# A chunked recurrence on TensorE: the order of its half-height matmuls, and where the key products are made and masked

**Trace summary.** One profiled execution on the slowest core, in us unless ns is written; L12 is line 12 of the kernel. 1 busy time (PEld: TensorE's weight loads), 2 busy tenths in 40 slices (PEclk: granted clock), 3 DMA queues, 4 the chain that ended last, 5 costly groups with the idle time before them and its releaser, 6 DMA issues. The chain is left out here.

```text
span 4247.5 us, 74998 instructions
## 1 busy us (share of the span) xinstructions
PE 3856.6 (91%) x22716; PEld 2497.3 (59%) x22716; DVE 3074.7 (72%) x5474; ACT 2793.3 (66%) x5888; POOL 397.8 (9%) x516
## 2 busy tenths in 40 slices
PE   7996599999997699899999999999999999998465
PEld 4554488888886577655555555555555555555455
DVE  2222566666566667689989989998998999898645
ACT  2232645555553466588888888888888888886132
POOL 0000111111111000000000000000000000000757
PEclk9887699999997599999999999999999999998577
DMA  6331100000001200020000000000000000000232
GB/s 72 39 39 27 24 1 0 0 0 0 0 0 30 62 13 1 8 84 4 5 0 5 9 0 4 5 5 0 4 5 0 4 4 5 0 0 14 71 81 65
DMA packets 207459, 73.41 MB, mean 17 GB/s; under 512 B 191201, under 2 KB 199905, under 8 KB 207361
## 3 DMA queue, kind: packets, MB, share of 16 engines
q1 hardware_dynamic: 200128, 61.20, 7.7%
q0 software_dynamic: 7232, 10.95, 0.8%
HBM read 36.42 MB, written 29.33 MB: 15 GB/s over the span
## 5 line engine op out<-in xcount | busy, mean ns | idle before, releaser
L2039 DVE TENSOR_TENSOR D_El<-D_E,D_Eh 128x896 f16<-128x896 f32 x1372 | 1498.3, 1092 | 216.3 <-ACT D_E L2024 192.7
L2024 ACT ACTIVATE D_E<-D_pS 128x896 f32<-128x896 f32 x1372 | 1241.3, 916 | 0.1
L2023 ACT ACTIVATE D_Eh<-D_pS 128x896 f16<-128x896 f32 x686 | 629.0, 917 | 212.6 <-PE D_pO L2001 207.9
L1983 PE MATMUL D_pS<-D_qhi,Fhl 128*128 128x448 f16 x2744 | 744.3, 353 | 5.3 <-DMA D_qlo<-Fhl 5.3
L2001 PE MATMUL D_pO<-D_Eh,ftok 128*128 128x448 f16 x2744 | 743.2, 352 | 1.4 <-DVE D_El L2039 1.4
L1983 PE MATMUL D_pS<-D_qlo,Fhl 128*128 128x448 f16 x2744 | 744.1, 353 | 0.0
L2001 PE MATMUL D_pO<-D_El,ftok 128*128 128x448 f16 x2744 | 743.1, 352 | 0.0
L2037 DVE CAST D_Eh<-D_E 128x896 f16<-128x896 f32 x686 | 425.3, 620 | 0.0
L1983 PEld LDWEIGHTS D_pS<-D_qhi,Fhl 128*128 (+1 forms) x2744 | 268.6, 98 | 256.6 <-DMA D_qlo<-Fhl 5.6
L2001 PEld LDWEIGHTS D_pO<-D_Eh,ftok 128*128 (+1 forms) x2744 | 266.3, 98 | 258.4 <-DVE D_El L2039 8.3
L1983 PEld LDWEIGHTS D_pS<-D_qlo,Fhl 128*128 (+1 forms) x2744 | 268.8, 98 | 251.3 <-issue 1.3
(11 more groups left out here) (338 smaller groups left out, 5015.5 us busy)
## 6 DMA issues: line engine op xcount, KB each, us to landing
expert_rows<-D_zeros SPq DMA_DIRECT2D x32, 265.4 KB
A_xa<-in_x SPq DMA_DIRECT2D x8, 784.0 KB, 14.3
A_xb<-in_x SPq DMA_DIRECT2D x8, 784.0 KB, 14.1
E_rest<-expert_rows SPq DMA_DIRECT2D x24, 146.0 KB
h_tokens<-A_hst SPq DMA_DIRECT2D x28, 112.0 KB
B_hin<-h_tokens SPq DMA_DIRECT2D x28, 112.0 KB, 2.7
O_hin<-h_tokens SPq DMA_DIRECT2D x28, 112.0 KB, 2.6
h_rwkv<-O_ho SPq DMA_DIRECT2D x28, 112.0 KB, 2.5
```

Of the source, the lines that this page charges most:

```text
L1983: m = pe.matmul(pS[:, r % 3, half, 0:QH], keys, q[:, b % 2, half * QH:half * QH + QH], start=(q is qhi), stop=(q is qlo))
L2023: act.activation(Eh[:, r % 3], pS[:, r % 3, :, 0:QH], ACT.Exp, scale=1.0 / (FS * FS))
L2024: act.activation(E[:, r % 3], pS[:, r % 3, :, 0:QH], ACT.Exp, scale=1.0 / (FS * FS), accum_out=den[:, bass.ds(b * U + n, 1)]).then_inc(s_E, 1)
L2039: dve.tensor_tensor(El[:, r % 3], E[:, r % 3], Eh[:, r % 3], ALU.subtract).then_inc(s_lo, 1)
```

**Timings so far.**

| what | value |
|---|---|
| median of 3 runs | 4249.15 us (4221.9 to 4261.51) |
| the profiled execution, its own time | 4249.32 us |
| its span | 4247.5 us |
| its mean granted TensorE clock | 0.928 of full speed |
| PE busy | 3856.6 us, 91% of the span, 22716 matmuls |
| DVE busy | 3074.7 us, 72% |
| ACT busy | 2793.3 us, 66% |
| POOL busy | 397.8 us, 9% |

**Reference program.**

```python
def step(S, inp):
    r_t, dec_t, k_t, v_t, kk_t, a_t = inp
    b_t = kk_t * a_t
    sa = jnp.einsum('bvk,bk->bv', S, -kk_t)
    S = S * dec_t[:, None, :] + sa[:, :, None] * b_t[:, None, :] + v_t[:, :, None] * k_t[:, None, :]
    o_t = jnp.einsum('bvk,bk->bv', S, r_t)
    return (S, o_t)
...
_, o = jax.lax.scan(step, S0, (tm(r), tm(decay), tm(k), tm(v), tm(kk), tm(a)))
```

**Patch.** The key products (K against Q and R, into the right half of pT) were made between inner and merge of level 1 and masked after `keys` on VectorE. They now follow each tile's other products directly, and one mask instruction of 512 columns replaces two of 256. The functions `key_products` and `key_mask` and two semaphores go. In `keyed` the two half-height matmuls with Z come first and those with PM behind them, and `keyed` comes ahead of `hidden` on TensorE. `out` was run per tile, with three matmuls each, around inner of level 4; now the matmuls with V of both tiles come before that inner, and those with U of both tiles, then those with Z of both tiles, behind it.

```diff
--- before.py
+++ after.py
@@ -364,11 +364,11 @@
         pO = bS[:, :, 128:256]
         pU = tiles(bS[:, 0, 256:384])
         pZ = bS[:, 1, 256:384].rearrange("p (x v) -> p x v", x=2)
-        (s_hp, s_hid, s_wp, s_wa, s_th, s_el, s_g, s_cum, s_exp, s_tok, s_rs, s_bonus, s_sc, s_T, s_FT, s_prod, s_pL, s_prodk, s_mask, s_maskk,
+        (s_hp, s_hid, s_wp, s_wa, s_th, s_el, s_g, s_cum, s_exp, s_tok, s_rs, s_bonus, s_sc, s_T, s_FT, s_prod, s_pL, s_mask,
          s_xi, s_xt, s_ML, s_X, s_Y, s_Ys, s_pX, s_V, s_pN, s_N, s_pU, s_U, s_pZ, s_Zs, s_Z, s_pO, s_O, s_clear) = (
             sem(x) for x in ("hidden", "hidden_copied", "lora", "lora_biased", "tanh", "single_decays", "gate_stored",
                              "cumulated", "exponentials", "token_rows", "bonus_sums", "bonus_stored", "scaled", "turned",
-                             "turned_copied", "products", "first_lower", "key_products", "masked", "key_masked",
+                             "turned_copied", "products", "first_lower", "masked",
                              "inverse_started", "transpose_started", "level_masks", "inverse", "inner", "inner_copied", "merge", "values", "keyed", "keyed_copied", "updates", "updates_copied",
                              "state_sum", "state_decayed", "state", "out", "out_stored", "level_masks_cleared"))
         block = ctx.enter_context(nc.Block())
@@ -442,7 +442,7 @@
 
             def turn(i, p):
                 pe.wait_ge(s_sc, i + 1)
-                wait(pe, s_maskk, 2 * i)
+                wait(pe, s_mask, 2 * i)
                 for y in range(4):
                     m = pe.transpose(pT[0][:, y * 128:y * 128 + 128], RBK[:, p, y], c["eye"][:, :])
                 m.then_inc(s_T, 1)
@@ -451,17 +451,12 @@
                 pe.wait_ge(s_FT, i + 1)
                 for t in range(2):
                     f = FT[t * D:t * D + D, p, :]
-                    pe.matmul(pT[t][:, 0:256], f[:, B * 128:B * 128 + 128], f[:, 0:256], start=True, stop=True).then_inc(s_prod, 1)
+                    pe.matmul(pT[t][:, 0:256], f[:, B * 128:B * 128 + 128], f[:, 0:256], start=True, stop=True)
+                    pe.matmul(pT[t][:, 256:512], f[:, K * 128:K * 128 + 128], f[:, 0:256], start=True, stop=True).then_inc(s_prod, 1)
                 wait(pe, s_X, 2 * LEVELS * i)
                 for t in range(2):
                     f = FT[t * D:t * D + D, p, :]
                     pe.matmul(pL[t], f[:, Q * 128:Q * 128 + 128], f[:, B * 128:B * 128 + 128], start=True, stop=True).then_inc(s_pL, 1)
-
-            def key_products(i, p):
-                pe.wait_ge(s_mask, 2 * i + 2)
-                for t in range(2):
-                    f = FT[t * D:t * D + D, p, :]
-                    pe.matmul(pT[t][:, 256:512], f[:, K * 128:K * 128 + 128], f[:, 0:256], start=True, stop=True).then_inc(s_prodk, 1)
 
             def inner(i, p, l):
                 pe.wait_ge(s_ML, LEVELS * i + l)
@@ -482,15 +477,15 @@
                     pe.matmul(pX[t][:, 1, :], Ys[:, l - 1, t, :], XX[:, p, t, 1, :], start=True, stop=True).then_inc(s_pX, 1)
 
             def keyed(i, p):
-                pe.wait_ge(s_maskk, 2 * i + 2)
-                pe.wait_ge(s_V, i + 1)
                 wait(pe, s_O, i)
-                for t in range(2):
-                    pe.matmul(pN[:, t, :], PM[:, p, t, 256:384], V[:, p, t, :], start=True, stop=False)
                 pe.wait_ge(s_Z, i + 1)
                 for t in range(2):
                     h = slice(t * D, t * D + D)
-                    m = pe.matmul(pN[:, t, :], FT[h, p, Q * 128:Q * 128 + 128], flat(Z[h, p]), start=False, stop=True)
+                    pe.matmul(pN[:, t, :], FT[h, p, Q * 128:Q * 128 + 128], flat(Z[h, p]), start=True, stop=False)
+                pe.wait_ge(s_mask, 2 * i + 2)
+                pe.wait_ge(s_V, i + 1)
+                for t in range(2):
+                    m = pe.matmul(pN[:, t, :], PM[:, p, t, 256:384], V[:, p, t, :], start=False, stop=True)
                 m.then_inc(s_pN, 1)
 
             def update(i, p):
@@ -513,24 +508,26 @@
                     m = pe.matmul(flat(pZ[t * D:t * D + D]), RBK[:, p, B, t, :], U[:, t, :], start=False, stop=True)
                 m.then_inc(s_pZ, 1)
 
-            def out(i, p, t):
-                if t == 0:
-                    pe.wait_ge(s_Z, i + 2)
-                h = slice(t * D, t * D + D)
-                pe.matmul(pO[:, t, :], PM[:, p, t, 384:512], V[:, p, t, :], start=True, stop=False)
-                pe.matmul(pO[:, t, :], PM[:, p, t, 128:256], U[:, t, :], start=False, stop=False)
-                m = pe.matmul(pO[:, t, :], FT[h, p, R * 128:R * 128 + 128], flat(Z[h, p]), start=False, stop=True)
-                if t == 1:
-                    m.then_inc(s_pO, 1)
+            def out_values(i, p):
+                pe.wait_ge(s_Z, i + 2)
+                for t in range(2):
+                    pe.matmul(pO[:, t, :], PM[:, p, t, 384:512], V[:, p, t, :], start=True, stop=False)
+
+            def out(i, p):
+                for t in range(2):
+                    pe.matmul(pO[:, t, :], PM[:, p, t, 128:256], U[:, t, :], start=False, stop=False)
+                for t in range(2):
+                    h = slice(t * D, t * D + D)
+                    m = pe.matmul(pO[:, t, :], FT[h, p, R * 128:R * 128 + 128], flat(Z[h, p]), start=False, stop=True)
+                m.then_inc(s_pO, 1)
 
             def step(i, p, front=True, inv=True, state=True):
                 f, s = (i + 1, 1 - p), (i - 1, 1 - p)
                 if inv: products(i, p)
+                if state: keyed(*s)
                 if front: hidden(*f)
-                if state: keyed(*s)
                 if inv:
                     inner(i, p, 1)
-                    key_products(i, p)
                     merge(i, p, 1)
                 if state:
                     state_values(*s)
@@ -542,9 +539,9 @@
                 if inv: inner(i, p, 3)
                 if front: cumulate(*f)
                 if inv: merge(i, p, 3)
-                if state: out(*s, 0)
+                if state: out_values(*s)
                 if inv: inner(i, p, 4)
-                if state: out(*s, 1)
+                if state: out(*s)
                 if inv: merge(i, p, 4)
                 if front: turn(*f)
                 if inv:
@@ -732,7 +729,7 @@
                 wait(dve, s_X, 2 * LEVELS * (i - 1))
                 for t in range(2):
                     dve.wait_ge(s_prod, 2 * i + t + 1)
-                    dve.tensor_tensor(PM[:, p, t, 0:256], pT[t][:, 0:256], c["mask"][:, 0:256], ALU.mult).then_inc(s_mask, 1)
+                    dve.tensor_tensor(PM[:, p, t, :], pT[t], c["mask"][:, :], ALU.mult).then_inc(s_mask, 1)
                 dve.wait_ge(s_pL, 2 * i + 2)
                 for t in range(2):
                     m = dve.tensor_tensor(XX[:, p, t, 0, :], pL[t], c["pair"][:, 0:128], ALU.mult)
@@ -744,11 +741,6 @@
                 dve.wait_ge(s_xt, 2 * i + 1)
                 dve.tensor_tensor(XX[:, p, :, 1, :], XX[:, p, :, 1, :], rep(c["eye"][:, :], 2), ALU.add).then_inc(s_xt, 1)
 
-            def key_mask(i, p):
-                for t in range(2):
-                    dve.wait_ge(s_prodk, 2 * i + t + 1)
-                    dve.tensor_tensor(PM[:, p, t, 256:512], pT[t][:, 256:512], c["mask"][:, 256:512], ALU.mult).then_inc(s_maskk, 1)
-
             def merged(i, p, l):
                 for t in range(2):
                     dve.wait_ge(s_pX, 2 * LEVELS * i + 2 * (l - 1) + t + 1)
@@ -774,7 +766,6 @@
                 if inv: mask(i, p)
                 if front: keys(*f)
                 if inv:
-                    key_mask(i, p)
                     merged(i, p, 1)
                 if front: lora(*f)
                 if inv: merged(i, p, 2)
```

**Outcome.** New time over old: 1.0047, so close to no change.

The changed kernel takes 4261.41 us, the median of 20 runs (4248.55 to 4283.77), against 4242.38 us before (20 runs, 4221.90 to 4266.44): 1.0047 times, 95% interval 1.0028 to 1.0066, that is 12 to 28 us slower.

What follows compares the result with a forecast made beforehand. The prediction took the inverse levels' chain through VectorE and ScalarE to fix where TensorE's work can go in the recurrence. 49 steps times (0.6 - 0.5) us is about 5 us slower than 4249: 4254 us, between 4212 and 4290.

Steps and rivals of the forecast that it cites:

- The tail: End of each recurrence step: pairing out's two matmuls with Z saves 0.41 us, with one drain fewer about 0.5 us.
- The head: Start of each step: key products add about 0.4 us, wider masks about 0.55 us, before level 1; net loss 0.6 us.
- this wait for ScalarE: Level 1's merge, at 907.57, waits for XX and ScalarE, whose hidden copies come later, to about 908.4 or 908.6.
- The other side: Gaps absorb the head's delay and fewer height switches all count: 1.0 us less a step, 4200 us; over 1% faster 0.12.

**Why the prediction was right, and where its sizes were off.**

The forecast was that the kernel stays within 1%, at 4254 us, as a gain at the step's tail and a loss at its head nearly cancel. The kernel took 4261.41 us, 1.0047 times the time before. So it stayed within 1%, and for the reason given; but the loss forecast was 5 us, and the one measured, 12 to 28 us, does stand out of the spread of 20 runs.

**The main cause.** Making the key products ahead of the first mask, and masking them in the same instruction, delays level 1 of the inverse by more than the pairing of the state's half-height products saves: its merge starts 4.73 us after the step's first products instead of 4.06. With the pairing alone, the key products left where they were, a step of the recurrence took 15.89 us; with both, 16.64; before, 16.46. So the pairing gives 0.57 us a step, 27.4 us in all, and moving the key products and their masks costs 0.75 us a step, 36.0 us in all. The recurrence is 8.6 us longer.

**The tail.** Bringing the two half-height matmuls with the state in out side by side was to save 0.4 us, and one drain less 0.1, together 0.5 us. Right in mechanism: a pair takes 0.42 us until the next matmul, where one alone took 0.41. With only the order of out changed, a step fell by 0.60 us and the kernel took 0.9909 times its time. The 0.1 us that the sum lacked is the slower first matmul behind a half-height one: inner of level 4 took 0.55 us until the next matmul where it stood behind one, and 0.44 where it did not. The Trainium skill, "TensorEngine Tiling (Array Packing)", section "Key Properties", says that tiles of the array operate independently and that a change of tiling mode drains TensorE. The trace agrees with the first: four half-height instructions ran in 0.43 us, the time of two full-height ones. Of the second it shows a cost that fits, about 0.4 us for a change of height and back, but not the draining itself.

**The head.** The first mask was to start 0.4 us later, the masks to take 0.55 us more, and merge of level 1 to come 0.8 to 1.0 us later. The first two were right: 0.36 and 0.53 us. Merge came only 0.67 and 0.77 us later, in steps of two kinds that alternate, since before the change inner of level 1 had been ready 0.2 us before TensorE got to it. The prediction then took 0.2 to 0.4 us off again, as TensorE would fill part of the wait with work moved forward and the key products no longer stood between inner and merge, and came to a net loss of 0.6 us a step. That step was wrong: with everything but the order of out changed the loss was 0.76 us, all of merge's delay, and nothing was won back. The tail's 0.5 was too small also, and the errors nearly cancel: 0.76 - 0.60 is 0.16 us, where 0.1 was forecast. That the difference came out so near is in part luck.

**What in the head costs.** With out paired, a step takes 15.86 us with the old head. The key products at the head, but their masks late and hidden ahead of keyed: 16.07. Hidden behind keyed besides: 16.33. The masks wide and early besides: 16.64. So 0.31 us is the wide masks that hold up XX on VectorE, 0.26 us the hidden copies that now hold up Ys on ScalarE, and the other 0.21 us came with the key products at the head. In the kernel with 16.07 us inner of level 1 starts 0.44 us after its input XX is done, behind TensorE's own work, and so it is not the later first mask that holds inner there. That part was not split further: this kernel differs from the one with 15.86 us also in the order inside keyed and in masking the key products after the additions of level 1, not before. These shares hold for undoing the changes in this order: putting hidden first while the masks stayed wide gained nothing (16.63 us), since merge waits for the later of the two. The prediction named this wait for ScalarE too, but gave it no size.

**The other side.** The strongest way to a faster kernel was that fewer switches of height take 1.0 us a step off TensorE. Nearly so: its busy time in a step fell by 0.87 us, from 16.01 to 15.14. But its idle time rose from 0.48 to 1.52 us, as level 1 starts later and TensorE has nothing to fill the wait.

**What stays open.** The recurrence explains 8.6 of the measured 12 to 28 us. A straight line through the runs whose clock was recorded, one slope for all kernels, gives 3.8 us more for each 0.001 that a run's mean granted clock is lower; at equal clock it puts the changed kernel 10 us above the kernel before, the kernel with only the order of out changed 31 below, the one with all but out changed 42 above, and the one with the pairing alone, the key products left in place, 27 below, close to what their recurrences show (8.6, -28.4, 36.5 and -27.4 us). The mean granted clock of the changed kernel's 20 runs was 0.9283, against 0.9291 and 0.9304 in the runs of the kernel before that stood beside the experiments, a difference of 3 to 8 us by that line. In the recurrence it was 0.99 to 1.00 in both. Whether the change has any part in the lower clock elsewhere was not tried.

**What to carry to other kernels.**

Work can leave the busiest engine and the kernel still get slower: when a latency chain runs through several engines, ask what each moved instruction stands ahead of, and move only what the chain's first link does not wait for. Here pairing half-height matmuls was worth having, 0.57 us a step, and the key products belonged in the gap between inner and merge, where TensorE waited for ScalarE anyway. If two waits end near each other, undoing one shows only their distance; undo both to see what they cost.

**What the runs showed of the hardware.**

- Matmuls over 64 rows from the two halves of the partitions run side by side: the key products of both tiles, four instructions of 256 columns, took 0.43 us (897.08 to 897.51), where two instructions of 256 columns over all 128 rows took 0.44 (898.60 to 899.04). Four instructions ran in the time of two. Both tiles' first products (x4 at 896.54) started before either tile's key products (x4 at 897.08), though the kernel lists them tile by tile.
- A change between half and full height costs about 0.4 us there and back. With only the order of out changed, the two full-height pairs with U took 0.54 us until the half-height pair began (890.08 to 890.62) and such an x4 took 0.44 us ahead of another full-height one (889.64 to 890.08): 0.1 us on the way in. The half-height x4 of 128 columns took 0.42 us until merge (890.62 to 891.05), against 0.22 us within a run of half-height ones (897.51 to 897.73 in the changed kernel): 0.2 us on the way out. The first full-height matmuls behind it are slower by another 0.1 us: inner of level 4 took 0.55 us behind a half-height matmul (915.11 to 915.66 in the kernel before) and 0.44 us behind full-height ones (889.64 to 890.08). The four instructions of two paired tiles and the two of one tile took the same time, 0.42 and 0.41 us, as the two tiles run side by side and the change of height is paid once either way.
- A mask of 512 columns took 686 ns on average, one of 256 columns 410 to 420, not half: one wide instruction is cheaper than two narrow ones, and yet the wrong thing at the head.
- In the changed kernel VectorE started the first mask after 1.17 us in every other step and after 1.26 in those between, at the same order of instructions; where the mask was late by 0.09 us, the step took 16.75 us, and in the others 16.56. The steps of the kernel before were of one kind, 16.48 us, but for the first and the last. What sets this was not looked into.
